# Selective scan: du*B by ScalarE with time on the partitions, turned into PSUM by TensorE; the product by C on GpSimd

## The diff under test

ScalarE makes du*B with time on the partitions: the du of a chunk is turned once by TensorE and kept in SBUF by VectorE (in the place of the du it came from), B is turned into one column per state and block of 128 steps, and a product is then four activations with B's column as the scale. TensorE turns the product back, eight transposes a unit, into the PSUM banks where the decays lay; the decays go to SBUF. VectorE scans each channel half by itself, starting from the last state of the chunk before. The product by C moves to GpSimd, which takes C from rows that DMA has spread over the partitions from a copy in DRAM. Splitting and spreading of B and C fall away, and the scan states have two slots instead of three.

```diff
-        Bn = work[:, 6 * HF * L:6 * HF * L + DEEP * BANK].rearrange("p (k t) -> p k t", t=BANK)
+        Cn = work[:, 6 * HF * L:6 * HF * L + DEEP * BANK].rearrange("p (k t) -> p k t", t=BANK)
...
+        duT = [[sp[x][:, :, c * BANK:(c + 1) * BANK].rearrange("p f (b d) -> p f b d", d=HF * P) for c in range(NC)] for x in pair]
+        BLOCKS = BANK // P
...
-        hC = tok[:, 2:2 + RING, :]
+        hC = hs[:, RING:2 * RING, :]
+        dA = tok[:, 2:2 + RING, :]
...
+            def C_rows(p):
+                for l in layers:
+                    for x_ in (1, 0):
+                        sp_.wait_ge(act_done, at(act_of, p, f"xd{l}{x_}"))
+                        if (p, l) != (0, 0):
+                            sp_.wait_ge(hC_ready, unit_number(p, l, 0))
+                        sp_.dma_start(rows[x_], xd[x_][R + N:R + BC, :]).then_inc(C_kept, 16)
+                    for k, (x_, c, n) in enumerate(SCAN):
+                        U = unit_number(p, l, k)
+                        if k == 0:
+                            sp_.wait_ge(C_kept, 16 * 2 * (p * NL + l + 1))
+                        after(sp_, hC_ready, U - DEEP)
+                        sp_.dma_start(Cn[:, k % DEEP, :], rows[x_][n:n + 1, c * BANK:(c + 1) * BANK].partition_broadcast(P)
+                                      ).then_inc(C_landed[k % DEEP], 16)
...
-                        after(pool, h_ready, U - DEEP)
-                        if k >= DEEP and SCAN[k - DEEP][1] == 0:
-                            m = SCAN[k - DEEP][2]
-                            owner = SCAN[k - DEEP][0]
-                            pool.wait_ge(acoef_made, (scan_number(p, l, owner) + 1) * HF)
-                            nc.gpsimd.tensor_tensor(carry[:, :, m:m + 1], slot(hs, k - DEEP, STATES)[:, :, BANK - 1:BANK], acoef[owner][:, :, m:m + 1],
-                                                    ALU.mult).then_inc(carried, 1)
-                        after(pool, B_copied, U)
-                        if (x_, c, n) == (1, 0, 0):
-                            pool.wait_ge(du1_ready, (p * NL + l + 1) * HF)
-                        product = nc.gpsimd.tensor_tensor(slot(dBu, k, DEEP), halves(du[x_], c),
-                                                          Bn[:, k % DEEP, :].unsqueeze(1).broadcast_to([P, HF, BANK]), ALU.mult)
+                        pool.wait_ge(h_ready, HF * (U + 1))
                         if c == 0:
-                            product.then_inc(dBu_ready, 1)
-                        else:
-                            product.then_inc(dBu_made, 1)
-                            pool.wait_ge(dBu_made, carry_number(p, l, k))
-                            pool.wait_ge(carried, carry_number(p, l, k))
-                            nc.gpsimd.tensor_tensor(slot(dBu, k, DEEP)[:, :, 0:1], slot(dBu, k, DEEP)[:, :, 0:1], carry[:, :, n:n + 1],
-                                                    ALU.add).then_inc(dBu_ready, 1)
+                            nc.gpsimd.tensor_copy(last[:, :, n:n + 1], slot(hs, k)[:, :, BANK - 1:BANK]).then_inc(last_kept, 1)
+                        pool.wait_ge(C_landed[k % DEEP], 16 * (U // DEEP + 1))
+                        after(pool, y_added, U - RING)
+                        nc.gpsimd.tensor_tensor(slot(hC, k), slot(hs, k),
+                                                Cn[:, k % DEEP, :].unsqueeze(1).broadcast_to([P, HF, BANK]), ALU.mult).then_inc(hC_ready, 1)
...
+                    def products(k):
+                        U = unit_number(p, l, k)
+                        x_, c, n = SCAN[k]
+                        if n == 0:
+                            act.wait_ge(duT_kept, duT_number(p, l, k // N) + 1)
+                            act.wait_ge(B_kept, p * NL + l + 1)
+                        after(act, dBu_ready, U - DEEP)
+                        for b in range(BLOCKS):
+                            act.activation(dBu[:, k % DEEP, b * HF * P:(b + 1) * HF * P], duT[x_][c][:, b // 2, b % 2, :], ACT.Copy,
+                                           scale=BT[:, x_, c * BLOCKS + b, n:n + 1]).then_inc(product_made, 1)
...
+                    def decays(k):
+                        U = unit_number(p, l, k)
+                        x_, c, n = SCAN[k]
+                        if U >= RING:
+                            act.wait_ge(h_ready, HF * (U - RING + 1))
+                        if (c, n) == (0, 0) and x_ == 1:
+                            act.wait_ge(delta1_ready, (p * NL + l + 1) * HF)
                         for f in range(HF):
-                            if x_ == 0:
-                                act.wait_ge(dve_done, at(dve_of, p, f"delta{f}{l}0"))
-                            else:
-                                act.wait_ge(delta1_ready, (p * NL + l) * HF + f + 1)
-                            act.activation(acoef[x_][:, f, :], A_s[:, l, f, :], ACT.Exp,
-                                           scale=delta[x_][:, f, BANK:BANK + 1]).then_inc(acoef_made, 1)
-                    def copy_B(k):
-                        U = unit_number(p, l, k)
-                        after(act, B_spread, U)
-                        after(act, dBu_ready, U - DEEP)
-                        act.activation(Bn[:, k % DEEP, :], ps[:, 0, :], ACT.Copy).then_inc(B_copied, 1)
+                            act.activation(slot(dA, k)[:, f, :], delta[x_][:, f, c * BANK:(c + 1) * BANK], ACT.Exp,
+                                           scale=A_s[:, l, f, n:n + 1]).then_inc(dA_ready, 1)
...
                     def scan():
-                        for k in range(AHEAD):
-                            copy_B(k)
-                        for k, (x_, c, n) in enumerate(SCAN):
-                            U = unit_number(p, l, k)
-                            if (c, n) == (0, 0):
-                                decay_across(x_)
-                            if k + AHEAD < len(SCAN):
-                                copy_B(k + AHEAD)
-                            after(act, h_ready, U - RING)
-                            for f in range(HF):
-                                act.activation(ps[:, 4 + HF * (k % RING) + f, 1:BANK], delta[x_][:, f, c * BANK + 1:(c + 1) * BANK], ACT.Exp,
-                                               scale=A_s[:, l, f, n:n + 1]).then_inc(dA_ready, 1)
+                        products(0)
+                        for k in range(len(SCAN)):
+                            decays(k)
+                            if k + 1 < len(SCAN):
+                                products(k + 1)
...
+                FRONT = RING + 1
+                def turn_product(k):
                     if k < len(SCAN):
-                        if k > 0:
-                            after(pe, B_copied, unit_number(p, l, k) - 1)
-                        spread(k, 0, 0, B_spread)
+                        U = unit_number(p, l, k)
+                        pe.wait_ge(product_made, BLOCKS * (U + 1))
+                        if U >= RING:
+                            pe.wait_ge(h_ready, HF * (U - RING + 1))
+                        for b in range(BLOCKS):
+                            for f in range(HF):
+                                at_ = (b * HF + f) * P
+                                ins = nc.tensor.transpose(ps[:, 4 + HF * (k % RING) + f, b * P:(b + 1) * P],
+                                                          dBu[:, k % DEEP, at_:at_ + P], ident[:, :])
+                        ins.then_inc(dBu_ready, 1)
+                def turn_du(q):
+                    x_, c = divmod(q, NC)
+                    if x_ == 0:
+                        pe.wait_ge(dve_done, at(dve_of, p, f"du1{l}0"))
+                    else:
+                        pe.wait_ge(du1_ready, (p * NL + l + 1) * HF)
+                    if q > 0:
+                        pe.wait_ge(duT_kept, duT_number(p, l, q))
+                    for b in range(BLOCKS):
+                        for f in range(HF):
+                            at_ = c * BANK + b * P
+                            ins = nc.tensor.transpose(ps[:, b // 2, ((b % 2) * HF + f) * P:((b % 2) * HF + f + 1) * P],
+                                                      du[x_][:, f, at_:at_ + P], ident[:, :])
+                    ins.then_inc(du_turned, 1)
+                def turn_B(l):
+                    pe.wait_ge(dve_done, at(dve_of, p, f"relu0{l}1"))
+                    for x_ in pair:
+                        for t in range(TB):
+                            ins = nc.tensor.transpose(ps[:, 6, (x_ * TB + t) * N:(x_ * TB + t + 1) * N],
+                                                      xd[x_][R:R + N, t * P:(t + 1) * P], ident[R:R + N, R:R + N])
+                    ins.then_inc(B_turned, 1)
...
                     for k, (x_, c, n) in enumerate(SCAN):
                         U = unit_number(p, l, k)
                         if n == 0 and k > 0:
+                            turn_product(k + FRONT)
                             before = SCAN[k - 1]
```

(129 more changed lines are left out.)

## The computation

```python
def selective_scan(u, delta, A, B, C, D):
    def step(h, inp):
        d_t, B_t, C_t, u_t = inp
        dA = jnp.exp(d_t[..., None] * A)
        h = dA * h + (d_t * u_t)[..., None] * B_t[:, None, :]
        y = jnp.einsum('bdn,bn->bd', h, C_t)
        return (h, y)
    ...
    return jnp.moveaxis(ys, 0, 1) + u * D
```

## Baseline

| | |
|---|---|
| median of 3 runs | 1607.48 us (1604.44 to 1608.26) |
| the profiled execution | 1604.35 us, span 1602.5 us |
| VectorE busy | 1325.3 us, 83% |
| TensorE busy | 1220.2 us, 76% |
| GpSimd busy | 929.2 us, 58% |
| ScalarE busy | 842.0 us, 53% |
| mean granted TensorE clock | 0.955 |
| GpSimd, du*B (L409), 256 times | 602.4 us, mean 2355 ns |
| ScalarE, copy of B (L534), 256 times | 153.0 us, mean 598 ns |
| TensorE, spreading of B and C (L689), 512 times | 201.2 us |
| VectorE, splitting B and C (L966, L968, L970, L972, L973) | 58.2 us |
| DMA | 9.68 MB moved, mean 6 GB/s |

### Its profile

The page is one execution under the profiler, slowest core; times in us unless marked ns, Lnnn a source line. Parts: engine busy times, 40 slices in busy tenths (PEclk is TensorE's granted clock), DMA queues, the critical chain, the costliest instruction groups (busy, mean ns, idle before and its releaser), DMA issues.

```text
span 1602.5 us, 12186 instructions
## 1 busy us (share of the span) xinstructions
PE 1220.2 (76%) x3648; PEld 610.0 (38%) x3648; DVE 1325.3 (83%) x1119; ACT 842.0 (53%) x1288; POOL 929.2 (58%) x700
## 2 busy tenths in 40 slices
PE   5667677785777776999985777678667777779997
PEld 3222222232222224777631222223222222257775
DVE  4899999779999985866557999996799999668563
ACT  3655555365555536555466555553655555455555
POOL 1287777118777735656505877760387777266663
PEclk9889999997999997999997999999889999979999
DMA  5000000000000000000000000000000000000000
GB/s 145 0 0 0 1 0 1 0 0 0 1 0 1 1 0 27 1 1 1 1 27 0 0 0 1 0 1 0 0 1 0 0 1 0 0 1 1 0 1 27
DMA packets 14869, 9.68 MB, mean 6 GB/s; under 512 B 2034, under 2 KB 14291, under 8 KB 14803
## 3 DMA queue, kind: packets, MB, share of 16 engines
q1 hardware_dynamic: 14802, 8.91, 2.0%
HBM read 6.81 MB, written 2.10 MB: 6 GB/s over the span
## 4 chain that ended last, share of the span: by engine, by line
PE 39%; DVE 32%; issue 22%; ACT 4%; DVEq 1%; POOL 1%; SPq 0%; DMA 0%; POOLq 0%; ACTq 0%
DVE tok L1009 18%; PE ps L827 17%; PE ps L689 6%; DVE hs L1000 6%; PE ps L734 3%; PE ps L771 2%; PE ps L749 2%; PE ps L682 2%; PE ps L704 2%; ACT dBu L454 1%; ACT dBu L452 1%; PE ps L668 1%; DVE work L979 1%; DVE work L1016 1%; PE ps L758 1%
## 5 line engine op out<-in xcount | busy, mean ns | idle before, releaser
L409 POOL TENSOR_TENSOR dBu<-sp,work 128x1024 f32<-128x1024 f32 x256 | 602.4, 2355 | 109.0 <-DVE hs L1000 88.1
L1000 DVE TENSOR_TENSOR_SCAN hs<-ps,dBu 128x1024 f32<-128x1024 f32 x256 | 586.5, 2293 | 15.0 <-ACT ps L548 14.5
L720 PE MATMUL ps<-tok,ident 128*128 128x512 f32 x1024 | 486.9, 599 | 0.0
L689 PE MATMUL ps<-bcs,sel 96*128 96x512 bf16 x512 | 201.2, 396 | 301.1 <-DVE tok L1009 235.4
L534 ACT ACTIVATE work<-ps 128x512 f32<-128x512 f32 x256 | 153.0, 598 | 397.1 <-PE ps L689 396.5
L548 ACT ACTIVATE ps<-work,A_s 128x511 f32<-128x511 f32 x512 | 331.6, 684 | 23.3 <-DVE hs L1000 23.2
L1009 DVE TENSOR_TENSOR tok<-hs,ps 128x1024 f32<-128x1024 f32 x256 | 308.7, 1206 | 2.2 <-PE ps L689 2.2
L422 POOL TENSOR_TENSOR glo<-dBu,ghi 128x512 fp32r<-128x512 f32 x144 | 190.6, 1324 | 142.1 <-ACT ghi L597 142.1
L689 PEld LDWEIGHTS ps<-bcs,sel 96*128 96x128 bf16 x512 | 49.7, 98 | 544.7 <-DVE tok L1009 405.7
L720 PEld LDWEIGHTS ps<-tok,ident 128*128 128x128 f32 x1024 | 199.3, 195 | 138.3 <-issue 129.2
L827 PE MATMUL ps<-xhi,w_parts 128*128 128x512 f32 x576 | 194.6, 420 | 2.9 <-ACT dBu L605 2.2
(11 more groups left out here) (146 smaller groups left out, 1187.8 us busy)
## 6 DMA issues: line engine op xcount, KB each, us to landing
tok<-in_L_attn_x SPq DMA_DIRECT2D x4, 512.0 KB, 5.2
w_s<-in_L_ffn_w SPq DMA_DIRECT2D x2, 1024.0 KB, 9.0
out<-tok SPq DMA_DIRECT2D x4, 512.0 KB, 3.2
dBu<-in_L_attn_in_proj_w SPq DMA_DIRECT2D x1, 512.0 KB
w_s<-in_L_ffn_sw SPq DMA_DIRECT2D x3, 128.0 KB, 4.3
dBu<-in_L_attn_out_proj_w SPq DMA_DIRECT2D x1, 256.0 KB
dBu<-in_L_attn_x_proj_w SPq DMA_DIRECT2D x1, 192.0 KB
dBu<-in_L_attn_dt_proj_w SPq DMA_DIRECT2D x1, 128.0 KB
```

The costliest lines, as they stand in the source:

```text
L409: product = nc.gpsimd.tensor_tensor(slot(dBu, k, DEEP), halves(du[x_], c), Bn[:, k % DEEP, :].unsqueeze(1).broadcast_to([P, HF, BANK]), AL ...
L689: nc.tensor.matmul(ps[:, bank, :], sel[:, kind + n:kind + n + 1].broadcast_to([3 * BC, P]), bcs[x_][:, c * BANK:(c + 1) * BANK], start=Tru ...
L720: ins = nc.tensor.matmul(ps[:, 2 + f, :], ident[:, :], slot(hC, k)[:, f, :], start=False, stop=n == N - 1)
L1000: nc.vector.tensor_tensor_scan(hs[:, k % STATES, :], banks(4 + HF * (k % RING), HF), dBu[:, k % DEEP, :], 0.0, ALU.mult, ALU.add).then_inc ...
```

## A guess before measuring

The prediction took ScalarE as the bound at 3.1 us a unit and summed 1607 - 51 - 41 - 15 + 8 = 1508 us, taken as 1505 us, with a range of 1450 to 1580 us.

## Measured

The kernel now needs 7.1% less time.

| | before | after |
|---|---|---|
| median | 1607.87 us (1604.44 to 1608.45, 4 runs) | 1493.89 us (1491.53 to 1495.59, 4 runs) |
| the profiled execution's span | 1602.5 us | 1493.8 us |
| TensorE busy | 1220.2 us, 76% | 1330.1 us, 89% |
| VectorE busy | 1325.3 us, 83% | 1057.1 us, 71% |
| ScalarE busy | 842.0 us, 53% | 1106.0 us, 74% |

The ratio of the times is 0.9294, 95% interval 0.9276 to 0.9313: 7% faster.

What follows compares the result with a forecast made beforehand.

Steps and rivals of the forecast that it cites:

- the pace: Scan units: the pace falls by 0.2 us in each of 256 units, 51 us gained.
- the chunk changes: 12 places inside the layers where the chunk changes: 3.4 us less at each, 41 us gained.
- the net gain of 7 us for all the rest: Everything besides scan pace and chunk switches: about 15 us gained, 8 us lost.
- ScalarE becomes the bound, at 3.1 us a unit: Scan units: two exponentials at 648 ns and four activations near 0.44 us make ScalarE slowest, 1.3 + 1.8 = 3.1 us.
- A chunk change costs 4.6 us before and 1.2 us after: Where the chunk changes inside layers: 4.6 us extra before, mostly taken up by other engines' room after, priced at 1.2 us.
- 15 us from the removed split of B and C, less 8 us for turning du and for the longer tail: Split and its gap at the start: 15 us gained, some 4 us a layer; turning du and tail lose 2 us a layer.
- The way to the other side: Engine handovers with two slots each, or late C rows: 3.6 us a unit, about 1640 us; chance of slower 0.10.
- VectorE about 2.4 us, GpSimd 2.36, TensorE 2.7 us a unit: Scan units: needs of the other engines for half scans, product by C, and sum with transposes, all below ScalarE's 3.1 us.

## Afterwards

### Why the prediction came out as it did

The prediction was 1505 us with a range of 1450 to 1580; the time is 1493.9 us, inside it. The direction held, and so did the core of the mechanism: VectorE is relieved and ScalarE becomes the bound. But that the time is so near is luck. Of the three terms, the pace was 74 us too small, the chunk changes were 41 us of gain that does not exist, and the net gain of 7 us for all the rest came out as a loss of 16 us, 12 inside the scans and 4 outside.

**The main cause.** The kernel is 114 us faster because the product by C left VectorE, which had set the pace of the 256 scan units (a unit is one state of one chunk of 512 steps). With that product alone put back on VectorE the kernel took 1692.9 us: in the new kernel the product's place is worth 199 us, and with the product on VectorE all the rest of the change costs 87 us against the kernel before. After the change ScalarE sets the pace at 2.82 us a unit instead of VectorE's 3.31, which gives 256 x 0.49 = 125 us. GpSimd had room for the product because du*B, an instruction as long (2355 ns), had gone to ScalarE and TensorE. From the first scan of a layer to its last gate product, over the four layers, the traces show only 113 us less, so 12 us are taken back there, some 10 us of them where the du of the next chunk is turned, 12 times 0.8 us or a little more. Outside the scans 4 us are lost: 109 us together, as the spans of the two traces say (1602.5 and 1493.8 us).

**ScalarE becomes the bound, at 3.1 us a unit: the right engine, the term mis-sized.** The durations were right: 0.49 us was forecast for an activation of 256 columns, measured 495 ns; a decay took 711 ns, by the rows of before 684. What failed is the pace made of them, 3.1 us where 2.82 us were measured. The forecast took busy time divided by count as the pace, as the page before does, and that takes off 36 ns of each decay. In the trace after, two decays of 711 ns together last 1.32 us, so the second starts 0.61 us behind the first: neighbours overlap by 0.1 us. Busy time over count counts that overlap only between the two decays of a pair and not between a decay and the product beside it, so it takes off half of it. Six activations take 4 x 495 + 2 x 711 - 6 x 95 = 2832 ns. The Trainium skill, "ScalarE: Activation LUTs", section "What ACT_TABLE_LOAD costs", states that back-to-back activations overlap by about 93 ns and that a one-column operand in memory adds about 93 ns; this trace agrees with the first by the 0.1 us above, and no run here isolates the second. The kernel before showed the overlap too, in its timeline, with decays of 684 ns each:

```profile
135.61 1.29 ACT L548 ACTIVATE ps<-work,A_s 128x511 f32<-128x511 f32 x2
```

The term of 51 us for the pace should have been 125 us.

**A chunk change costs 4.6 us before and 1.2 us after: the step that failed.** The prediction read 7.89 us between two products by C in the chain of waits as one unit and 4.6 us of waiting. VectorE's timeline shows another product in between, at 145.97 us: it was two units of 3.31 us and one gate product, and a chunk of 54.24 us is 16 x 3.31 us and 1.28 us for the change. After, the change costs ScalarE about 1.3 us, near the forecast 1.2 us: the gate product, the D term and the first sum follow each other in the same PSUM banks, with GpSimd standing 4.02 us meanwhile, and 1.24 us of that reach ScalarE. So the term of 41 us is about nothing. What a chunk does lose anew, 0.8 us, it loses in its middle, where TensorE turns the next du. With half of the sums over the states left out on TensorE this loss was gone and ScalarE's wait at the change was still 1.23 us.

**15 us from the removed split of B and C, less 8 us for turning du and for the longer tail: the net gain of 7 us did not come.** Outside the scans the kernel took 4.3 us more, and the turning of du inside them costs the 10 us above. In the first layer the first scan started at 87.14 us before and at 87.17 us after. The start of the scans in the kernel after (timeline, start us, length us, line):

```profile
74.22 3.20 POOL L418 TENSOR_TENSOR sp<-work 128x1024 f32<-128x1024 f32 x1
75.26 3.25 DVE L1013 TENSOR_TENSOR sp<-work 128x1024 f32<-128x1024 f32 x1
...
79.67 1.22 DVE L1013 TENSOR_TENSOR sp<-work 128x1024 f32<-128x1024 f32 x1
80.96 1.97 PE L724 MATMUL ps<-ident,sp 128*128 128x128 f32 x8 [12.82 <-DVE sp L1013]
...
82.96 1.22 DVE L1024 COPY sp<-ps 128x1024 f32<-128x1024 f32 x1 [2.06 <-PE ps L724]
84.22 1.70 ACT L539 ACTIVATE dBu<-sp,BT 128x256 f32<-128x256 f32 x4 [8.94 <-DVE sp L1024]
85.98 1.10 PE L707 MATMUL ps<-ident,dBu 128*128 128x128 f32 x8 [0.83 <-ACT dBu L539]
87.17 2.33 DVE L1039 TENSOR_TENSOR_SCAN hs<-tok,ps 128x512 f32<-128x512 f32 x2 [2.99 <-ACT tok L550]
```

du is ready at 80.89 us, 2.7 us earlier than before (83.62), but turning it, keeping it, multiplying and turning back take 6.3 us until the first scan, where 3.5 us were enough. Part of the time that the split left free also went: the product at 75.26 took 3.25 us beside GpSimd's at 74.22, where the same product takes 1.22 us at 79.67. The Trainium skill, "GPSIMD Engine Reference", section "1. Specifications", says that GpSimd shares its SBUF interfaces with VectorE, with contention where VectorE has two SBUF inputs; this pair shows it. The scans, with one input in SBUF and one in PSUM, do not suffer: GpSimd's product keeps its 2365 ns beside them.

**The way to the other side: handovers and late rows of C.** It did not happen. No wait for the rows of C shows in the trace after (the 256 KB of a unit landed 3.1 us after issue, into four slots), and in the calm part of a chunk the handovers hide behind ScalarE. At the chunk changes GpSimd and VectorE stand for 3 to 4 us with both slots filled; that three slots would end this was not tried.

**VectorE about 2.4 us, GpSimd 2.36, TensorE 2.7 us a unit:** measured 2.33 to 2.45, 2.37 and 2.59 us. TensorE's 2.7 us took 1.88 us for the sum, its length, where the next work starts after 1.72 us; and GpSimd also copies a last state in each unit of a first chunk, which makes 2.45 us or more where it is full. TensorE was closer to the bound than its place in the forecast suggests: with a quarter of ScalarE's products left out the calm pace fell only to TensorE's 2.59 us and the kernel by 24 us, with half of the sums left out on TensorE it took 1487.2 us, hardly less, and with both 1435.3 us.

### What to carry to other kernels

Moving an instruction off the engine without idle time is worth the distance to the next engine's pace, not the instruction's duration: here 1.2 us left VectorE and 0.49 us a unit came back. Make the pace of a row of short instructions from the start distances in a timeline, not from durations or from busy time over count. Before a distance between two rows of a chain is called a wait, count in the timeline how many units lie in it. When the limits stand close together (2.82, 2.59, 2.5 us here), leave out work on one engine, then on two at once: the gains of 24, 7 and 59 us told more than the busy shares, which put TensorE first with 89%.

### What the runs showed of the hardware

- A half scan that takes its first state from an SBUF column takes 1266 ns, one that starts from zero 1206 ns, 256 of each: 60 ns for the column.
- A scan takes nearly twice as long as a plain operation on as many elements: 128x1024 took 2293 ns as a scan and 1206 ns as a product. The Trainium skill, "DVE: opcode table, instruction layouts, handler registers and perf-mode slots", section "6. Datapath and trigger behaviour", says that the scan's program runs at half throughput; the rows agree.
- Eight fp32 transposes of 128x128 follow each other in 0.87 to 0.88 us, 0.11 us each, between fp32 matmuls, with a granted clock of 1.00 (2.4 GHz) in the stretch 120 to 135 us of the kernel after.
- Two products with all operands in SBUF, one on GpSimd and one on VectorE, slow each other: 3.20 us instead of 2.35 and 3.25 us instead of 1.22.
